# One decoder layer on eight cores: new orders and loads in the projection stage, `wo` no longer centred, operand copies shared by two engines

**Profile.** One profiled execution on the slowest core, in us unless ns is written; L12 is line 12 of the kernel. 1 busy time (PEld: TensorE's weight loads), 2 busy tenths in 40 slices (PEclk: granted clock), 3 DMA queues, 4 the chain that ended last, 5 costly groups with the idle time before them and its releaser, 6 DMA issues.

```text
span 121.1 us, 1905 instructions; the slowest of 8 cores (119.5 to 121.1 us)
## 1 busy us (share of the span) xinstructions
PE 102.6 (85%) x622; PEld 71.1 (59%) x622; DVE 79.5 (66%) x181; ACT 61.0 (50%) x115; POOL 44.5 (37%) x86
## 2 busy tenths in 40 slices
PE   6889969795992999898599978997998999999900
PEld 2368944474962648677436566644563888889700
DVE  5038723856856499999699997995427426447472
ACT  0003560619674827988567879968781022405100
POOL 7604430483826013988999970000002300000020
PEclk9999999999997699999999999999999999999998
DMA  2899999808999999999999600000000000000002
GB/s 57 231 286 302 324 273 343 295 28 282 249 287 311 322 336 326 323 306 337 353 343 365 248 13 0 0 5 0 0 0 0 3 0 5 0 0 0 5 0 87
DMA packets 5050, 20.11 MB, mean 166 GB/s; under 512 B 816, under 2 KB 1584, under 8 KB 4144
## 3 DMA queue, kind: packets, MB, share of 16 engines
q0 software_dynamic: 720, 11.01, 27.9%
q1 hardware_dynamic: 4320, 8.97, 24.1%
HBM read 19.72 MB, written 0.26 MB: 165 GB/s over the span
## 4 chain that ended last, share of the span: by engine, by line
PE 32%; POOL 22%; DMA 20%; issue 9%; DVE 6%; SPq 4%; ACT 4%; DVEq 0%; ACTq 0%; POOLq 0%
PE bank L936 21%; DMA wo_raw<-wo 13%; PE score L936 8%; DMA x_sb<-x 7%; POOL wo_lo L591 6%; POOL wo_half L578 5%; SPq L461 4%; PE score L952 3%; POOL wo_raw L587 3%; DVE stats L708 3%; POOL wo_hi L589 2%; POOL rstd L509 2%; POOL m_hl L569 2%; ACT prob L651 1%; POOL q_rot L554 1%
## 5 line engine op out<-in xcount | busy, mean ns | idle before, releaser
L776 DVE CUSTOM_DVE_ANT_0 score<-score,mask_sb 128x512 f32<-128x512 f32 (+3 forms) x32 | 25.7, 848 | 5.1 <-PE score L936 4.9
L509 POOL TENSOR_TENSOR rstd<-mv,expo 128x1 f32<-128x1 f32 x12 | 7.1, 595 | 59.1 <-DVE mv L715 59.0
L651 ACT ACTIVATE prob<-bank 128x512 f32<-128x512 f32 (+2 forms) x40 | 20.6, 559 | 5.3 <-PE bank L936 4.0
L936 PE MATMUL bank<-qT,kT 128*128 128x512 f32 (+3 forms) x64 | 16.5, 332 | 0.6 <-ACT prob L651 0.3
L936 PE MATMUL score<-kT,qT 128*128 128x512 f32 (+1 forms) x48 | 16.1, 417 | 0.1
L936 PE MATMUL bank<-wkv,xT 128*128 128x256 f32 x64 | 15.0, 382 | 0.6 <-DVE wkv L737 0.6
L936 PE MATMUL bank<-no_data 128*128 128x512 bf16 x43 | 13.0, 431 | 1.5 <-POOL no_data L520 1.1
L936 PEld LDWEIGHTS bank<-qT,kT 128*128 128x128 f32 x64 | 10.7, 189 | 5.3 <-ACT prob L651 2.9
L936 PEld LDWEIGHTS bank<-wkv,xT 128*128 128x128 f32 x64 | 11.6, 190 | 2.5 <-issue 1.0
L664 ACT ACTIVATE looked<-w_gu_first 128x1024 bf16<-128x1024 f32 x10 | 10.5, 1055 | 0.1
L936 PE MATMUL bank<-prob,v_sb 128*32 128x448 f32 (+7 forms) x128 | 9.2, 411 | 0.0
(11 more groups left out here) (117 smaller groups left out, 183.9 us busy)
## 6 DMA issues: line engine op xcount, KB each, us to landing
w_gu_first<-ffn_gu POOLq DMA_DIRECT2D x3, 2048.0 KB, 18.6
w_down<-ffn_down POOLq DMA_DIRECT2D x1, 3584.0 KB, 33.5
xT<-x_t SPq DMA_DIRECT2D x8, 256.0 KB, 9.0
x_sb<-x SPq DMA_DIRECT2D x8, 256.0 KB, 10.8
wq_raw<-w_q SPq DMA_DIRECT2D x1, 1024.0 KB, 11.4
wo_raw<-wo SPq DMA_DIRECT2D x1, 1024.0 KB, 16.2
w_gu_last<-ffn_gu POOLq DMA_DIRECT2D x1, 1024.0 KB, 21.4
gate_sc<-gate_scale SPq DMA_DIRECT2D x1, 896.0 KB, 28.5
```

The source lines that it names most:

```text
L509: nc.gpsimd.tensor_tensor(rstd[:, slot:slot + 1], mv[:, slot, 1:2], expo[:], ALU.pow).then_inc(rstd_ready, 1)
L651: nc.scalar.activation(prob[:, g % CG, PROB_AT[b]:PROB_AT[b + 1]], bank[SHIFTED[turn % 3]][:, ST_FIRST[b]:ST_FIRST[b] + ST_WIDTH[b]], ACT. ...
L776: op = nc.vector.tensor_tensor_reduce(sc, sc, mask_sb[:, S - width:S], 1.0, -3 * BIG, ALU.add, ALU.max, rowmax[:, g, qb:qb + 1])
L936: return nc.tensor.matmul(o, l, r, start=start, stop=stop)
```

**Starting point.**

| what | value |
|---|---|
| median of 3 runs | 123.56 us (123.18 to 123.58) |
| the profiled execution's own time | 122.93 us |
| its span, core 7 (the eight cores: 119.5 to 121.1) | 121.1 us |
| TensorE busy | 102.6 us, 85% |
| VectorE busy | 79.5 us, 66% |
| ScalarE busy | 61.0 us, 50% |
| GpSimd busy | 44.5 us, 37% |
| data moved | 20.11 MB |

**Task.**

```python
x = x + layernorm(attention(layernorm(x), Wq, Wk, Wv, Wo))
x = x + layernorm(ffn(layernorm(x), gate_wq, gate_scale, up_wq, up_scale, down_wq, down_scale))

def attention(h, Wq, Wk, Wv, Wo):
    q, k, v = heads(h @ Wq.T), heads(h @ Wk.T), heads(h @ Wv.T)
    q, k = rope(q), rope(k)                        # k, v repeated for the 4 query heads of a group
    logits = where(causal, q @ k.T / sqrt(16), min)
    return merge(softmax(logits) @ v) @ Wo.T
def ffn(h, ...):
    return ((silu(h @ gate.T) * (h @ up.T)) @ down.T)
def layernorm(x): return (x - mean(x)) / sqrt(var(x) + 1e-5)
```

**Modification.**

- The step lists of all engines in the first stage are new, and so is the order of the loads: turned tiles are ahead of unturned ones, `wq` comes after the fourth turned tile, `w_kv` comes in halves, and `wo` is loaded once the statistics of tile 3 are there instead of all. Key tile t is turned (KT) two projections after its own. The last three KT steps stand between scores, with fewer filler matmuls.
- KM no longer follows the statistics of its tile, and KH waits for the inverse root by itself. ScalarE's first table load is asked for by a step of its own, ahead of the first V.
- GpSimd no longer sums, averages and centres `wo`; it only splits it in high and low parts. Instead VectorE subtracts the mean of the projected row (`Y_MID`, 128x512), ahead of MOST and TURNED, and Y1 reads the result.
- The high parts of the turned attention output and of the turned `x2` are copied in two halves, one on ScalarE and one on VectorE; in the feed-forward network the first products start with the first half. VectorE's statistics of `x2` come after XU instead of ahead of it.

```diff
-QE_ACT = [(0, 0), (0, 1), (1, 1), (2, 0), (2, 1)]
-QE_DVE = [(1, 0), (3, 1), (3, 0)]
+QE_ACT = [(0, 1), (1, 1), (0, 0), (3, 1), (3, 0)]
+QE_DVE = [(1, 0), (2, 0), (2, 1)]
...
-    def row(t):
-        dve.extend([("LN", SLOT[t]), ("MEAN", SLOT[t])])
-        pool.append(("LN", SLOT[t]))
-
-    def rotated(t):
-        dve.append(("KM", t))
-        pool.append(("KA", t))
-
-    pe += [("WARM", 13, TURNED[1]), ("WMEAN",), ("PJ", 0), ("PJ", 1), ("PJ", 2), ("XT",), ("KT", 0), ("PJ", 3), ("KT", 1), ("PJ", OWN), ("KT", 2),
-           ("PJ", 4), ("KT", 3), ("PJ", 5), ("QT", 0), ("KT", 4), ("PJ", 6), ("QT", 1), ("KT", 5), ("PJ", 7), ("KT", 6)]
-    act += [("V", 0), ("KH", 0), ("V", 1), ("KH", 1), ("XC",), ("V", 2), ("KE", 0), ("KH", 2), ("V", 3), ("KE", 1), ("KH", 3), ("KE", 2),
-            ("QH", 0), ("QH", 1), ("V", 4), ("KE", 3), ("KH", 4), ("QE", 0, 0), ("QE", 0, 1), ("V", 5), ("KE", 4), ("KH", 5), ("QE", 1, 1),
-            ("V", 6), ("KH", 6), ("KE", 5), ("QE", 2, 0), ("QE", 2, 1), ("V", 7), ("KE", 6), ("KH", 7), ("KE", 7)]
+    def statistics(*rows):
+        dve.extend(("LN", SLOT[t]) for t in rows)
+
+    def mean(*rows):
+        dve.extend(("MEAN", SLOT[t]) for t in rows)
+
+    def root(*rows):
+        pool.extend(("LN", SLOT[t]) for t in rows)
+
+    pe += [("WARM", 10, TURNED[1]), ("WMEAN",), ("PJ", 0), ("PJ", 1), ("PJ", 2), ("XT",), ("PJ", 3), ("KT", 0), ("PJ", OWN), ("KT", 1), ("PJ", 4),
+           ("KT", 2), ("PJ", 5), ("QT", 0), ("KT", 3), ("QT", 1), ("PJ", 6), ("KT", 4), ("PJ", 7)]
+    act += [("TABLE",), ("V", 0), ("KH", 0), ("XC",), ("KH", 1), ("KE", 0), ("V", 1), ("V", 2), ("KH", 2), ("V", 3), ("KE", 1), ("KH", 3), ("QH", 0), ("QH", 1),
+            ("KE", 2), ("V", 4), ("QE", 0, 1), ("KE", 3), ("QE", 1, 1), ("KH", 4), ("V", 5), ("QE", 0, 0), ("QE", 3, 1), ("KH", 5), ("KH", 6),
+            ("V", 6), ("KE", 4), ("QE", 3, 0), ("KE", 5), ("KH", 7), ("KE", 6), ("V", 7), ("KE", 7)]
     dve += [("WC", k) for k in range(HT)]
-    row(0)
-    row(OWN)
-    dve.append(("XN",))
-    rotated(0)
-    row(1)
-    rotated(1)
-    dve.append(("KL", 0))
-    row(2)
-    rotated(2)
+    statistics(0)
+    mean(0)
+    dve.append(("KM", 0))
+    statistics(OWN)
+    mean(OWN)
+    dve += [("XN",), ("KM", 1), ("KL", 0), ("KM", 2), ("KM", 3)]
+    statistics(1)
+    mean(1)
+    statistics(2)
+    mean(2)
+    statistics(3)
     dve.append(("KL", 1))
-    row(3)
-    rotated(3)
-    dve.append(("KL", 2))
-    row(4)
-    dve.append(("KL", 3))
-    row(5)
-    pool.append(("GU", 0))
-    dve += [("QM", 0), ("QM", 1)]
-    pool += [("QA", 0), ("QA", 1)]
-    rotated(4)
-    dve += [("QL", 0), ("QL", 1), ("KL", 4)]
-    pool.append(("GU", 1))
-    row(6)
-    rotated(5)
-    row(7)
-    dve += [("KL", 5), ("QE", 1, 0)]
+    mean(3)
+    statistics(4)
+    mean(4)
+    dve += [("QM", 0), ("KL", 2), ("QM", 1), ("KL", 3), ("KM", 4), ("QL", 0)]
+    statistics(5)
+    dve += [("QL", 1), ("KM", 5)]
+    mean(5)
+    dve.append(("QE", 1, 0))
+    statistics(6, 7)
+    dve.append(("KL", 4))
+    mean(6)
+    dve += [("KM", 6), ("QE", 2, 0), ("KL", 5), ("QE", 2, 1)]
+    mean(7)
+    dve += [("KL", 6), ("KM", 7)]
+    pool.append(("KA", 0))
+    root(0, OWN)
+    pool.append(("KA", 1))
+    root(1)
+    pool.append(("KA", 2))
+    root(2, 3)
+    pool.append(("KA", 3))
+    root(4)
+    pool += [("QA", 0), ("QA", 1), ("GU", 0), ("GU", 1), ("KA", 4), ("KA", 5)]
+    root(5)
     pool.append(("GU", 2))
-    rotated(6)
-    dve += [("KL", 6), ("QE", 3, 1), ("QE", 3, 0)]
-    rotated(7)
-    pool += [("LATE",), ("GU", 3), ("DOWN",)]
-
-
+    root(6)
+    pool += [("KA", 6), ("LATE",)]
+    root(7)
+    pool += [("KA", 7), ("GU", 3), ("DOWN",)]
...
-    for g, part in [(0, 1), (0, 2), (0, 3), (1, 3), (1, 2)]:
-        score(g, part)
-        pe.append(("KT", TT - 1) if (g, part) == (0, 1) else ("WARM", 2, TURNED[0]))
-        if (g, part) == (0, 1):
-            dve.append(("KL", TT - 1))
+    score(0, 1)
+    pe.append(("KT", TT - 3))
+    dve.append(("KL", TT - 1))
+    score(1, 1)
+    pe.append(("KT", TT - 2))
+    score(0, 2)
+    pe.append(("KT", TT - 1))
+    score(0, 3)
+    pe.append(("WARM", 1, TURNED[0]))
+    score(1, 3)
+    pe.append(("WARM", 2, TURNED[0]))
+    score(1, 2)
     act += looks[:2]
     maxima(0)
     pool.append(("MP", 0))
-    score(1, 1)
     pe.append(("WARM", 2, TURNED[1]))
-    wo_steps = [[("WO_SUM", HID // 2, h, 1) for h in range(GQ)],
-                [("WO_SUM", HID // 4, h, 2) for h in (0, 2)] + [("WO_SUM", HID >> k, 0, GQ) for k in (3, 4, 5)],
-                [("WO_SUM", HID >> k, 0, GQ) for k in (6, 7, 8, 9)] + [("WO_SPLIT", 0)], [("WO_SPLIT", 1)], [("WO_SPLIT", 2), ("WO_SPLIT", 3)]]
-    pool += [("MP", 1)] + wo_steps[0]
+    pool += [("MP", 1), ("WO_SPLIT", 0)]
...
-            if g + 1 < len(wo_steps):
-                pool += wo_steps[g + 1]
+            if g + 1 < GQ:
+                pool.append(("WO_SPLIT", g + 1))
...
-    dve += [("Y1_STATS",), ("MOST",), ("TURNED",), ("Y1",), ("FLAG",), ("X2_STATS",), ("X2",), ("XU",)]
+    dve += [("Y1_STATS",), ("Y_MID",), ("MOST",), ("TURNED",), ("Y1",), ("FLAG",), ("XU",), ("X2_STATS",), ("X2",)]
...
+        def turned_half(half):
+            return bank[(1, TURNED[1])[half]][:, 0:BANK // 2]
+
+        def attended_heads(half):
+            return turned_half(half).rearrange("p (b h i) -> p h b i", b=HB // 2, h=GQ)
+
+        def turned_heads(a, half):
+            return a[:].rearrange("p h (b i) -> p h b i", b=HB)[:, :, HB // 2 * half:HB // 2 * (half + 1)]
+
+        def x2T_half(parts, half):
+            return parts[:, 2 * half:2 * half + 2].rearrange("p k q -> p (k q)")
...
-            load(wkv_raw[:], w_kv, wkv_loaded)
-            load(xT[:, 0], x_t[0], xT_loaded[0])
-            load(x_tile(0), x[0], x_loaded[0])
-            load(xT[:, 1], x_t[1], xT_loaded[1])
-            load(x_tile(OWN), x_own, x_loaded[OWN])
+            def load_x(*tiles):
+                for t in tiles:
+                    load(x_tile(t), x_own if t == OWN else x[t], x_loaded[t])
+
+            def load_turned(*tiles):
+                for t in tiles:
+                    load(xT[:, t], x_t[t], xT_loaded[t])
+
+            for half in range(2):
+                chunks = slice(HT // 2 * half, HT // 2 * (half + 1))
+                load(wkv_raw[:, chunks], w_kv[:, chunks], wkv_loaded[half])
+            load_turned(0)
+            load_x(0)
+            load_turned(1)
             load(rope_k_sb[:], rope_k, rope_k_loaded)
+            load_turned(2)
+            load_x(OWN)
             load(ident_sb[:], ident, ident_loaded)
-            for t in range(2, TT):
-                load(xT[:, t], x_t[t], xT_loaded[t])
-                load(x_tile(t - 1), x[t - 1], x_loaded[t - 1])
-                if t == 3:
-                    load(wq_raw[:], w_q, wq_loaded)
-                    load(rope_q_sb[:], rope_q, rope_q_loaded)
-            load(x_tile(TT - 1), x[TT - 1], x_loaded[TT - 1])
+            load_turned(3)
+            load(wq_raw[:], w_q, wq_loaded)
+            load_x(1, 2, 3, 4)
+            load(rope_q_sb[:], rope_q, rope_q_loaded)
+            load_turned(4)
+            load_x(5, 6)
+            load_turned(5)
+            load_x(7)
+            load_turned(6, 7)
             load(mask_sb[:, S - 2 * P:S], mask_s, masks_loaded)
             load(late_raw[:], late_key, masks_loaded)
 
+            sp.wait_ge(stats_ready, SLOT[3] + 1)
+            load(wo_raw[:], wo, wo_loaded)
             sp.wait_ge(stats_ready, len(SEQ))
-            load(wo_raw[:], wo, wo_loaded)
             load(up_sc[:], up_scale, scales_loaded)
...
+                if kind == "TABLE":
+                    act.wait_ge(const_ready, 3)
+                    nc.scalar.activation(warm[:], expo[:], ACT.Exp)
...
-                elif kind == "WO_SUM":
-
-                    width, h, count = item[1:]
-                    if width == HID // 2 and h == 0:
-                        pool.wait_ge(wo_loaded, 16)
-                    src = wo_raw[:, h:h + count] if width == HID // 2 else wo_half[:, h:h + count, 0:2 * width]
-                    nc.gpsimd.tensor_tensor(wo_half[:, h:h + count, 0:width], src[:, :, 0:width], src[:, :, width:2 * width], ALU.add).then_inc(wo_sum_ready, 1)
-                    wo_sums[0] += 1
-                    if h + count == GQ:
-                        pool.wait_ge(wo_sum_ready, wo_sums[0])
                 elif kind == "WO_SPLIT":
                     h = item[1]
                     if h == 0:
-                        nc.gpsimd.tensor_scalar(wo_mean[:], wo_half[:, :, 0], -1.0 / HID, 0.0, ALU.mult, ALU.add).then_inc(wo_mean_ready, 1)
-                        pool.wait_ge(wo_mean_ready, 1)
-                    nc.gpsimd.tensor_scalar(wo_raw[:, h], wo_raw[:, h], 1.0, wo_mean[:, h:h + 1], ALU.mult, ALU.add).then_inc(wo_centred, 1)
-                    pool.wait_ge(wo_centred, h + 1)
+                        pool.wait_ge(wo_loaded, 16)
```

(71 more changed lines are left out.)

**After the run.** Faster: a run takes 5.8% less time than it did.

The changed kernel takes 116.3 us (median) where the kernel before took 123.46 us beside it, a ratio of 0.942 (0.939 to 0.944): 7.2 us less. The forecast was 119.0 us. The profiled executions took 122.93 and 116.37 us, with spans of 121.1 and 114.5 us; the traces cover the latter 6.6 us. One execution of the changed kernel took 125.29 us, with a granted clock of 0.84 on two cores of one die; executions of that kind are compared nowhere here.

A forecast was written before the change was run, and what follows sets the result against it. The first stage was taken as bound by a chain crossing four engines once a tile, fed by one load queue; in attention VectorE and TensorE were nearly full. 123.6 - 3.2 - 1.4, with 0 behind attention, gave 119.0 us, range 116.2 to 122.2.

The forecast's parts named there:

- The two terms that were halved: Gains forecast at about half the waits: 3.2 us in the first stage and 1.4 us in attention.
- the last term: Between attention and the feed-forward network: savings from halved copies against an added VectorE pass, counted as even, 0 us.
- First stage, counted as 3.2 us: Up to the last key tile's turning: waits of VectorE (4.05) and TensorE (2.36) sum to 6.4 us, half gained.
- The load order: First-stage loads: `wq` goes ahead of most unturned tiles, against VectorE's 4.05 us wait; part of the 3.2 us gain.
- Attention, counted as 1.4 us: In attention: TensorE's 2.9 us of waits for GpSimd's splits of maxima should go, about half gained, 1.4 us.
- Behind attention, counted as 0: Before the feed-forward network: halves save about 0.3 us on each of two copies, centring adds some 0.7: 0 us.
- The two halved copies: Between attention and the feed-forward network: two copies of 0.59 us, done in halves, save about 0.3 us each.
- The other side: New fixed orders wait for late unturned tiles on ScalarE, TensorE idles, its clock falls: 124.5 us; slower had chance 0.08.

**Why the prediction was right in direction and low in size.**

The change takes 7.2 us off 123.46 us; it was forecast to take 4.6 us off. The main cause is the first stage: its new step lists, all engines together, bring the first turned maxima on the slowest core from 44.02 to 39.42 us, 4.6 of the 6.6 us between the traces. The second is that GpSimd no longer sums and centres `wo`, together with the earlier load of `wo`, 2.5 us in attention. The stretch behind attention gives 0.55 us back.

The timed runs agree on the order. With the work on `wo` alone taken off GpSimd and its pass added on VectorE, the old kernel came to a ratio of 0.989; with that work alone put back, the changed kernel stood at 0.953 (117.09 us); the whole change gives 0.942. So the rest of the change is worth 4.7 points, 5.8 us, whether GpSimd still has that work or not, and the work itself 0.9 to 1.2 points, 1.1 to 1.4 us. Beside the first stage the 5.8 us hold the early load of `wo`, which no run has taken alone.

The time, 116.3 us, lies at the very edge of the forecast range of 116.2 to 122.2 us. The two terms that were halved, on the general ground that the queue's rate and the full engines would take the other half, came out too small by 1.4 and 1.1 us; the last term, too favourable by 0.55 us, hid a little of that.

**First stage, counted as 3.2 us, measured 4.6.** The forecast took two waits, 4.05 us of VectorE for a tile behind `wq` and 2.36 us of TensorE for the last key tile, and halved their sum. This is the term that was mis-sized, and in two ways.

- It left out what a wait of TensorE does to the work behind it. In the kernel before all eight cores waited 2.35 or 2.36 us ahead of the last turning, and the granted clock fell behind it on four of them. Cores 7 and 4 turned the tile at the same time, 38.65 us. This is the stretch from there to the first maxima, core 7 first, whose clock fell, and core 4 second, whose clock did not (columns: start and end, us; busy us of TensorE, its weight loads, VectorE, ScalarE and GpSimd, each with its count; mean granted clock; DMA share; GB/s):

```profile
38.65:44.02 5.37, 5.30 (x21) 3.15 (x21) 3.14 (x5) 2.79 (x5) 0.76 (x3) 0.74 1.00 322
```

```profile
38.65:42.87 4.22, 4.15 (x21) 2.15 (x21) 3.14 (x5) 2.78 (x5) 0.77 (x3) 1.00 1.06 316
```

  The same 21 matmuls take 1.15 us longer at a mean granted clock of 0.74, part of the stretch at 1.2 GHz instead of 2.4. TensorE looks fuller on the slower core's row (5.30 us busy for 4.15) and does no more. After the change there is no such wait, the clock reads 1.00 on all cores, and the way is 4.13 us. So, on the slowest core and up to the first maxima, 3.36 of the 4.6 us are the earlier turning (38.65 to 35.29), 1.15 the clock and 0.1 the rest. The Trainium skill, "TensorE: Matmul & The Clock Gate", section "What's actually happening", has it that the gate knows just a half and a full rate, and that how it meets a given kernel differs from run to run. Here it differs between cores of one execution with the same wait.

  What such a fall costs depends on what holds back the next stage. In the kernel before attention was held back by GpSimd, which began its work on `wo` when `wo` had landed, at 47.64 us on core 7 and 47.46 on core 4, and came to its last split at 71.76 and 71.56. So core 7 caught up there. The last maxima are turned on core 7 and on core 4 at

```profile
75.06 0.40 PE L936 MATMUL bank<-ident_r,m_hl 128*2 128x128 f32 x4
```

```profile
74.85 0.40 PE L936 MATMUL bank<-ident_r,m_hl 128*2 128x128 f32 x4
```

  so of the 1.15 us 0.21 are left. From the first to the last maxima it took 30.6 to 31.1 us on the four cores whose clock fell and 31.5 to 32.1 on the others; on core 4 the split against the kernel after would read 3.45 us for the first stage and 3.46 for attention. With nothing on GpSimd to wait for, the fall is paid in full: with the scores set behind the last turnings again in the changed kernel, a standstill of 1.4 us was followed by 6.55 us of work that another core did in 4.17 at the full clock, attention took 28.7 us on either core, and the kernel took 119.38 us instead of 116.26.
- It named places, where the lists as a whole were the cause. With the old load order put back into the changed kernel, `wq` again held up the statistics of tile 3 (at 19.98 us), and yet the last key tile was turned at 35.02 us against 35.29: VectorE's wait for that tile was not what the stage paid for. With the last rotation alone moved ahead of two query copies in the old kernel nothing was gained (ratio 1.005); with the late turnings alone in TensorE's old list the last turning came 3.9 us later and the kernel took 126.16 us beside 124.15; with the turnings one projection late in the changed kernel it took 124.79 us for 116.26. TensorE's turnings and VectorE's rotations, splits and statistics are worth something only in orders made for each other.

**The load order.** The forecast credited `wq` ahead of the unturned tiles. Alone in the old kernel this order cost 1.1% (TensorE waited 2.80 us for the first key tile, behind statistics of a tile that now came later). Under the new lists the old order lost 1.0 to 1.6 points of the ratio in the timed runs, while its trace, of an execution faster than the others, shows the same landmarks; how the loads make up that part stays open.

**Attention, counted as 1.4 us, measured 2.5.** The mechanism, splits of maxima held back on GpSimd behind the work on `wo`, is shown: without the sums and the centring, all else as before, the four waits of TensorE (2.9 us) were gone and first to last maxima took 28.7 us instead of 31.04. Halving was wrong, as the engines that looked full (digits of 9) took up nearly all of it: 2.3 of the 2.9 us. The other remedy, loading `wo` sooner, overlaps with this one: with the sums put back into the changed kernel the stretch took 30.08 us, so that 0.96 us of the 2.5 stayed and 1.56 went. With the pass on VectorE that replaces it, the centring's move is worth 1.4 us of the whole (ratio 0.989), and 1.1 to 1.4 us when taken back from the changed kernel.

**Behind attention, counted as 0, measured 0.55 us lost.** The added pass cost what was said: 0.75 us on VectorE, and from the first product of the output projection (WO) to the residual (Y1) 5.38 us for 4.71, 0.67 more. The two halved copies did not give 0.3 us each. The first brought WO forward by 0.11 us, as TensorE waits for both halves. The second gave nothing, 2.30 us for 2.31 from Y1 to the first gate product: in both traces three filler matmuls stand there, started 0.4 us after the turning without a wait for data, and the product starts 0.46 or 0.47 us behind the first of them in both. No run was made for this part; it rests on the two timelines.

**The other side**, named as stalls from the new fixed orders with a lower clock, 124.5 us, did not come from the change as it was made. The mechanism is real, though: with the turnings put one projection late it gave 124.79 us.

**What to carry to other kernels.**

Where several in-order engines pass tiles along, move the steps of all lists together: a step moved in one list alone was worth nothing or cost 2 us and more here, and the same steps moved together brought the end of the stage 4.6 us forward. Price a wait of TensorE with the stretch behind it: look at the granted clock of every core there, not at the busy share, which went up here when the clock went down. Then ask whether another engine holds back the next stage, as the 1.15 us lost to the clock shrank to 0.21 behind such an engine. A lightly loaded engine with small steps on the path (here two of 0.2 us on GpSimd for each key group) should have its long background work set in short pieces between those steps, or have it removed by algebra: subtracting one mean from the product cost 0.67 us, and centring the matrix first cost 2.3.

**What the runs showed of the hardware.**

The passes of GpSimd on `wo` and the look passes of VectorE, which square a landed piece of the feed-forward weights (128x1024) to find its largest square, took longer where they overlapped. In the kernel before, the timeline of GpSimd (start, us):

```profile
60.74 1.29 POOL L591 TENSOR_TENSOR wo_lo<-wo_raw,wo_hi 128x512 fp32r<-128x512 f32 x1
...
64.87 2.14 POOL L591 TENSOR_TENSOR wo_lo<-wo_raw,wo_hi 128x512 fp32r<-128x512 f32 x1
66.99 1.67 POOL L587 TENSOR_SCALAR wo_raw<-wo_raw,wo_mean 128x512 f32<-128x512 f32 x1
```

and of VectorE:

```profile
61.57 1.54 DVE L794 CUSTOM_DVE_ANT_0 looked_dve<-w_gu_first 128x1024 bf16<-128x1024 f32 x1
```

The same split took 1.29 us when begun ahead of the look passes and 2.14 between them, the centring 0.69 and 1.67, and the look passes 1.37 to 1.67 us where they take 1.22 alone. In the kernel after GpSimd is done with `wo` at 54.3 us, ahead of the first look pass at 55.1: all four splits take 1.29 and the looks 1.21 to 1.23. What is left on GpSimd beside a look pass is still slowed there: the cast of a group's maxima takes 0.19 us alone and 1.06 at 55.34 and 62.71 us, 0.2 us behind the start of a look. The Trainium skill, "Trainium Architecture — The Big Picture", section "What this means for kernel authors", says that the two engines share a pair of SBUF ports under an exclusive lock; the numbers agree with it, and no run separated it from other causes.
